# A two-layer attention and mixture-of-experts kernel: an earlier weight split, loads on a second queue, bounds held in registers

### Which function is being tuned?

```python
x = hidden_states.reshape(-1, h)
logits = x @ router_w
combine, dispatch = _top2_gating(logits, capacity)
expert_in = jnp.einsum('nec,nh->ech', dispatch, x)
hmid = jax.nn.silu(jnp.einsum('ech,ehf->ecf', expert_in, w1) + b1[:, None, :])
expert_out = jnp.einsum('ecf,efh->ech', hmid, w2) + b2[:, None, :]
y = jnp.einsum('nec,ech->nh', combine, expert_out)
shared = jax.nn.silu(x @ sw1 + sb1) @ sw2 + sb2
out = y + SHARED_SCALE * shared
```

### What was edited?

Three edits. VectorE's `w1_split` for the next expert moves from behind `y_copy` to ahead of it. Of the first chunk's five loads in each layer SyncE keeps two blocks and the load of the row numbers, and ScalarE issues the other two blocks, ahead of the activation of the item at which the chunks begin. The two bounds of GpSimd's indirect DMAs are put into registers once, where each DMA was given a constant.

```diff
+BY_SP_FIRST = 2
...
-                for b in range(D // BLK):
+                for b in range(BY_SP_FIRST if c == 0 else D // BLK):
                     sp.dma_start(xg[BLK * b:BLK * b + BLK, g % RING, :, :], by_block[:, :, BLK * b:BLK * b + BLK]).then_inc(gat[g % RING], 16)
...
+            last_slot, last_row = pool.to_reg(E * CAP - 1), pool.to_reg(2 * T - 1)
...
-                                        xr[:, t, :], None, bounds_check=E * CAP - 1, oob_is_err=False
+                                        xr[:, t, :], None, bounds_check=last_slot, oob_is_err=False
...
-                                            yo[:, g % RING, j, :], None, bounds_check=2 * T - 1, oob_is_err=False
+                                            yo[:, g % RING, j, :], None, bounds_check=last_row, oob_is_err=False
...
+            def first_chunk(l):
+
+                act.wait_ge(S.slots1, 512 * (l + 1))
+                act.wait_ge(S.slots2_even, 256 * (l + 1))
+                act.wait_ge(S.slots2_odd, 256 * (l + 1))
+                if l == 0:
+                    act.wait_ge(S.slots_zeroed, 16)
+                    act.wait_ge(S.rows_zeroed, 16)
+                by_block = x_slots[0:CH * P, :].rearrange("(i r) d -> r i d", r=BLK)
+                g = NCH * l
+                for b in range(BY_SP_FIRST, D // BLK):
+                    act.dma_start(xg[BLK * b:BLK * b + BLK, g % RING, :, :], by_block[:, :, BLK * b:BLK * b + BLK]).then_inc(gat[g % RING], 16)
...
                 for w in range(start, upto):
+                    if w == FRONT[l]:
+                        first_chunk(l)
                     silus(l, w)
...
+                    if c % CHUNKS == 3 and 0 <= c < NCH - CHUNKS:
+                        w1_split(E * l + c // CHUNKS + 1)
                     if w > 0 and c != -1:
                         y_copy(l, w - 1)
...
-                    if c % CHUNKS == 3 and 0 <= c < NCH - CHUNKS:
-                        w1_split(E * l + c // CHUNKS + 1)
```

### What does the profiler show before the change?

How to read it: one execution, slowest core, us unless ns; L and a number is a source line. 1 busy time by engine, 2 the same in 40 slices (tenths; PEclk the granted TensorE clock), 3 DMA queues, 4 the chain that set the end, 5 groups by cost and what they waited for, 6 DMA issues and landing times. The chain is left out here.

```text
span 777.5 us, 18451 instructions
## 1 busy us (share of the span) xinstructions
PE 708.2 (91%) x6152; PEld 643.6 (83%) x6152; DVE 525.9 (68%) x1665; ACT 449.7 (58%) x1144; POOL 454.4 (58%) x564
## 2 busy tenths in 40 slices
PE   6888789699999997888999998999999899999996
PEld 5777689699999995666777776777779799999996
DVE  5877775366556555867888989877777356665536
ACT  2566454244444443676878878787755344446545
POOL 7367777166666662334545776777767166666650
PEclk9999989899999998899999999999999899999999
DMA  7997111455556335233433444323101346555318
GB/s 252 313 317 171 45 48 55 57 109 109 103 98 129 80 96 135 92 98 109 148 90 98 124 124 140 94 92 121 53 30 52 50 75 135 110 92 114 91 60 290
DMA packets 167718, 89.38 MB, mean 115 GB/s; under 512 B 120576, under 2 KB 151890, under 8 KB 167528
## 3 DMA queue, kind: packets, MB, share of 16 engines
q1 hardware_dynamic: 156792, 70.02, 36.3%
q0 software_dynamic: 9216, 17.34, 6.6%
q10 hardware_dynamic: 1616, 0.84, 0.6%
HBM read 49.63 MB, written 39.67 MB: 115 GB/s over the span
## 5 line engine op out<-in xcount | busy, mean ns | idle before, releaser
L1289 ACT ACTIVATE hT<-bank,bias_T 128x256 f32<-128x256 f32 x448 | 175.7, 475 | 193.5 <-PE bank L917 193.4
L624 POOL DMA_INDIRECT y_rows<-yo,row_cur x160 | 168.7, 1054 | 124.3 <-DVE yo L1828 88.9
L1934 DVE TENSOR_REDUCE negp<-bank 128x2 f32<-128x512 f32 (+1 forms) x192 | 129.6, 685 | 45.6 <-PE bank L979 27.2
L938 PE MATMUL bank<-w_s,hT 128*128 128x128 f32 x1280 | 156.0, 275 | 0.0
L609 POOL DMA_INDIRECT x_slots<-xr,slot_u x128 | 131.4, 1026 | 41.6 <-issue 34.3
L938 PEld LDWEIGHTS bank<-w_s,hT 128*128 128x128 f32 x1280 | 150.0, 192 | 0.0
L917 PE MATMUL bank<-xT_hl,w_hl 128*128 128x256 f32 x960 | 136.5, 292 | 10.8 <-DVE xT_hl L1702 10.7
L693 POOL TENSOR_SCALAR_AFFINE_SELECT pt<-pt 128x512 f32<-128x512 f32 x128 | 86.0, 680 | 92.6 <-ACT pt L1372 92.3
L917 PEld LDWEIGHTS bank<-xT_hl,w_hl 128*128 128x128 f32 x960 | 122.0, 194 | 13.2 <-issue 11.6
L1372 ACT ACTIVATE pt<-bank 128x512 f32<-128x512 f32 x192 | 107.8, 596 | 40.6 <-PE bank L1000 38.7
L1828 DVE TENSOR_TENSOR yo<-bank,b_b 128x256 f32<-128x256 f32 x80 | 34.0, 425 | 103.8 <-PE bank L938 102.2
(11 more groups left out here) (214 smaller groups left out, 1209.4 us busy)
## 6 DMA issues: line engine op xcount, KB each, us to landing
xg_all<-x_slots SPq DMA_DIRECT2D x320, 32.0 KB
w_s<-in_L_ffn_w SPq DMA_DIRECT2D x32, 256.0 KB
qk_rows<-qks SPq DMA_DIRECT2D x16, 512.0 KB, 3.9
bdk<-qk_rows SPq DMA_DIRECT2D x187, 32.0 KB
qc<-qk_rows SPq DMA_DIRECT2D x45, 128.0 KB, 2.9
x_slots<-xg_all SPq DMA_DIRECT2D x1, 5440.0 KB, 21.2
y_rows<-xg_all SPq DMA_DIRECT2D x1, 4096.0 KB, 14.3
yab<-y_rows SPq DMA_DIRECT2D x16, 256.0 KB, 3.5
```

The source lines that it names most:

```text
L624: pool.indirect_dma_start(y_rows, bass.IndirectOffsetOnAxis(ap=row_cur[:, g % ROWS, j:j + 1], axis=0), yo[:, g % RING, j, :], None, bounds ...
L938: m = pe.matmul(yb(w, l)[:, j * P:(j + 1) * P], hT[:, w % 2, f, j * P:(j + 1) * P], wt[:, f, :], start=(f == 0), stop=(f == FT - 1))
L1289: a = act.activation(hT[:, w % 2, f, :], HB[2 * (w % 2) + f // 2][:, (f % 2) * 256:(f % 2) * 256 + 256], ACT.Silu, bias=bias_T[:, b0 + f:b ...
L1934: dve.tensor_reduce(dst, AB[(g + k) % 2][:, :].rearrange("p (j k) -> p j k", j=heads), AX.X, ALU.max, negate=True).then_inc(S.amax_done, 1)
```

### How long did it take before?

| | before |
|---|---|
| median of three runs | 774.4 us (773.38 to 777.24) |
| the profiled execution, own time | 779.2 us |
| its span | 777.5 us |
| TensorE matmul busy | 708.2 us, 91% |
| TensorE weight load busy | 643.6 us, 83% |
| VectorE busy | 525.9 us, 68% |
| ScalarE busy | 449.7 us, 58% |
| GpSimd busy | 454.4 us, 58% |
| mean granted TensorE clock | 0.975 |

### Did it help?

New time over old: 0.9955, so close to no change.

| | before | after |
|---|---|---|
| median | 775.39 us (771.73 to 780.59, 20 runs) | 771.95 us (768.19 to 775.67, 20 runs) |
| ratio | | 0.9955, 95% interval 0.9936 to 0.9973 |
| the profiled execution, own time | 779.2 us | 770.89 us |
| its span | 777.5 us | 769.1 us |
| TensorE matmul busy | 708.2 us | 704.7 us |

The change makes the kernel 3.4 us faster. The two profiled executions lie 8.4 us apart, more than the medians, so their difference has to be taken apart before it is used. The next fence is the chain of waits of the changed kernel at the start of the second layer's second expert, where the earlier trace rows showed 1.66 us.

A forecast was written before the change was run, and what follows sets the result against it. TensorE was taken to set the pace in both expert stages, with 3.22 us of matmuls per item. From 774.4 us, 3.2 for the weight split and 1.5 for the loads came off: 769.7 us, range 766.0 to 774.0.

The forecast's parts named there:

- the weight split: At expert borders, the split moved ahead of VectorE's copy readies activations earlier and removes a 0.23 us stall: 14 x 0.23 = 3.2 us.
- the loads: At each layer's first chunk, two block loads on ScalarE's queue shorten SyncE's serial issue: 1.8 us together, counted as 1.5.
- the registers: In GpSimd's queue, the 29 ns bound moves run about 11 us ahead of the indirect stores; counted as nothing.
- The way to the other side: At 12 expert borders, the earlier split meets weights not landed; each loses 0.5 us instead of 0.23, giving about 776 us.

### Why the time came out as it did

The forecast was 769.7 us, 4.7 us less than the 774.4 us that it started from; the kernel took 771.95 us against 775.39 us, 3.4 us less, ratio 0.9955 (0.9936 to 0.9973). The direction and the range (766.0 to 774.0) held. A gain of over 0.5%, which had the chance of 0.62, did not come: the median gain is 0.45%. Of the three terms, the weight split was sized rightly, the loads gave less than counted, and the registers, counted as nothing, gave something. That the time came within 2.3 us of the forecast is in part luck: what the registers gave, 1.4 us, and what late weights took, up to 1.7 us, both stood outside the sum and nearly cancel.

**The main cause.** Before the change, the first item of each new expert took 3.45 us instead of 3.22 us, because its input was split too late by VectorE. The weight split ahead of the copy takes this away: alone it gave a ratio of 0.9949 (0.9923 to 0.9975), and 13 of the 14 items went to 3.22 us. So they did in the changed kernel. The forecast's term, 14 x 0.23 = 3.2 us, is what the traces show (3.35 us in the profiled pair).

**The registers were counted as nothing, and that was wrong.** The forecast read that GpSimd's 29 ns moves were issued 11 us ahead of the last stores and took this for all of them. It is true only where stores queue up back to back. Where GpSimd waits first (for VectorE's copy, or for the slot numbers), the move stands behind that wait, and the indirect DMA starts 0.78 us after the data are there instead of 0.28 us. With only the two bounds in registers the ratio was 0.9961 (0.9934 to 0.9987). Half a microsecond off the critical path has an effect in two places. At an expert's start the late store of returned rows is still running when VectorE casts the next input: that cast took 0.58 us, without the late store 0.29 us, and this makes the same 0.23 us stall per expert that the split removes. Two kernels with one move per chunk show that the move's place is the cause: ahead of the wait, the store started 0.28 us after the copy and eight of the 14 items took 3.22 us; between wait and store, 0.77 us, and all 14 took 3.44 to 3.51 us. And the last 26 dispatches of the second layer are 1.4 us shorter, in six of seven kernels with that bound in a register.

So the gains of the parts overlap. The split takes the whole stall of 3.35 us away, and the registers alone take 2.4 us of the same stall. The stall was the sum of a late place in VectorE's order and of a collision with GpSimd; either remedy is enough for most of it. The times fit this, the split alone and the registers alone each giving 3 to 4 us and all three edits together 3.4 us, but their intervals are too wide to show it; the items in the traces do.

The collision agrees in part with the Trainium skill, SBUF — State Buffer, section "SBUF: two separate sides": VectorE, in an instruction that uses them, and GpSimd share a pair of ports that is taken as an exclusive lock for a whole instruction, and the loser waits. In the trace of the kernel before, the cast ends at 631.54, 0.12 us after the store's end at 631.42. But the traces do not show the store holding VectorE up for its whole length: over the ten kernels, 345 such casts began with at least 0.52 us of a store still to run, and they took 0.29 to 0.33 us and ended inside it. The 100 casts that began in a store's last 0.47 us all ended 0.10 to 0.19 us after its end.

**The loads were counted at 1.5 us and gave about 1.1 us.** The forecast took two issues of 0.45 us out of a chain and assumed that the data would follow. Over ten traces, the time from the last store into the slots to the first routed product was on average 7.76 us without and 7.19 us with the loads on ScalarE, 0.57 us per layer; with only these loads moved the ratio was 1.0000 (0.9975 to 1.0026), which has room for 1.1 us and for nothing. The likely reason is that more data are then in flight at once: the DMA engines' busy share between the first issue and the arrival in the first layer was 0.35 before and 0.47 after. No run isolated it. The Trainium skill, Trainium Kernel Development and Optimization, section "Key Constraints", states that queues of different engines share the same 16 DMA engines and that issuing from several saves only issue time; the 0.57 us against 0.9 us of issue time agree with it.

**The way to the other side was real, but rare.** The forecast named it: the earlier split may find weights that have not landed. It feared this at 12 experts' starts. It cost time at one, the second layer's third expert: VectorE waited 2.67 us there and one item of TensorE was 4.91 us long; with the split moved alone it waited 1.56 us, and the item was 3.81 us. With the loads of the weights issued one chunk earlier the wait disappeared, no expert's first item was long, and the ratio was 0.9928 (0.9897 to 0.9959). The early split is not the only way to meet late weights. In the run with only the slots' bound in a register, where the split came late, VectorE waited 1.76 us at the same place and the item took 5.36 us; there, as in the changed kernel, the second layer's first routed item had been short (3.21 and 3.20 us, against 5.94 us before). The time won at TensorE's restart is partly given back where the weights' load has not kept up.

**What the sum would have been.** Items 3.2 us, dispatches 1.4 us, loads 1.1 us, less up to 1.7 us of late weights: 4.0 to 5.7 us. The measured 3.4 us lies below this, but its interval, 2.1 to 5.0 us, reaches into it. How long TensorE runs at a low granted clock after its idle time is the largest spread between these traces: the first items of the two layers took 7.75 to 11.75 us together, more than any term. Whether the change moves it stays open, but one thing points that way. In the second layer TensorE stood idle 2.44 to 2.77 us in the six kernels whose last 26 dispatches are short, and its first item then took 4.23 us on average; in the other four it stood idle 3.42 to 4.12 us, and the item took 5.47 us. One trace of each kernel does not show it: after 2.44 us of idle time an item took 4.70 us, and after 2.48 us 3.20 us.

### What carries over to other kernels?

Keep register writes, constants given as operands included, out of the place between a wait and the indirect DMA that it guards: ahead of the wait they were free, behind it they delayed the DMA by 0.5 us each time. A short stall of one engine can have two causes that end last together, here a late place in VectorE's order and a GpSimd store ending beside a cast; find out by doing each remedy alone before adding up their gains. When work is moved forward, look at how early its inputs arrive: one expert's weights came 2.7 us late for the early split.

### What did the hardware show that was not expected?

- A register move of 29 ns in GpSimd's queue delays the indirect DMA behind it by 0.5 us if both stand behind a wait (0.77 to 0.79 us against 0.28 to 0.30 us from the end of VectorE's write), also when the DMA does not read that register. Ahead of the wait it cost nothing, and between stores that queue up back to back the gap was 0.30 us with and without it.
- A cast of 128 x 256 elements on VectorE took 0.29 us alone and up to 0.58 us when it began in the last 0.47 us of an indirect DMA of GpSimd: it then ended 0.10 to 0.19 us after it. Begun earlier during such a DMA, it took 0.29 to 0.33 us. GpSimd's store of returned rows, 0.97 us as a rule, took over 1.05 us, up to 1.22 us, in 70 of 160 stores in the kernel before and in 16 with the registers alone, in many of them with VectorE at work beside it.
- The first routed item after an idle TensorE took between 3.20 and 5.97 us in ten traces. It took 3.20 us where the granted clock stayed at 1.00 after 2.48 us of idle time, and 5.94 us where it was at 0.50 after 3.85 us.
